# Loading each item's three register values singly, behind another operation

### What is the reference?

```python
def reference(x, src, dst, edge_type_20, edge_type_8, edge_weight1, ...):
    # L0: typed messages, weighted sum by destination
    #   h_all = einsum('ni,rio->nro', x, weight); agg = segment_sum(h_all[src, type] * w, dst); relu
    # L1: relu(x @ W + segment_sum((x @ M)[src], dst))
    # L2: attention with 4 heads: score per edge, segment_max, exp, segment_sum, output by node type
    # L3: two graph convolutions: segment_sum(norm * (x @ W[l])[src], dst) + b[l] + x @ resW + resb, relu
    x = _layernorm(x + L0(x))
    x = _layernorm(x + L1(x))
    x = _layernorm(x + L2(x))
    x = _layernorm(x + L3(x))
    return x
```

### What was edited?

Each load brings three registers for one item in place of eight for two. It stands one item ahead (in the scores on VectorE, behind the reduction over the masked scores), right behind the item's matmuls on TensorE, behind the one-hots on VectorE, behind the weighing on ScalarE. Item 0 is loaded when the object is made, and six sets of registers are kept. The matmuls, vector operations, DMAs and semaphores stay as they are.

```diff
@@ -428,18 +428,20 @@
 class ItemRegisters:
 
 
-    SETS = 4
+    SETS = 6
+    FIELDS = 3
 
     def __init__(self, eng, m, stage):
         self.eng, self.m = eng, m
-        self.sets = [[eng.alloc_register(f"{stage}_item{b}_{r}") for r in range(8)] for b in range(self.SETS)]
+        self.sets = [[eng.alloc_register(f"{stage}_item{b}_{r}") for r in range(self.FIELDS)] for b in range(self.SETS)]
+        self.load(0)
 
     def load(self, i):
-        if i % 2 == 0 and i < ITEMS:
-            self.eng.load(self.sets[i // 2 % self.SETS], self.m.items[0:1, i:i + 2, :].rearrange("p i f -> p (i f)"))
+        if i < ITEMS:
+            self.eng.load(self.sets[i % self.SETS], self.m.items[0:1, i, 0:self.FIELDS])
 
     def take(self, i, field, least, most):
-        return self.eng.snap(self.sets[i // 2 % self.SETS][i % 2 * 4 + field], min_val=least, max_val=most)
+        return self.eng.snap(self.sets[i % self.SETS][field], min_val=least, max_val=most)
 
     def slot(self, i):
         return self.take(i, I_SLOT, 0, 2 * RING - 2)
@@ -623,7 +625,6 @@
             regs = ItemRegisters(pe, m, stage)
             for i in range(ITEMS):
                 k = i % UNROLL
-                regs.load(i)
                 slot = regs.slot(i)
                 pe.wait_ge(onehot_ready, i + 1)
                 pe.wait_ge(added, i + 1)
@@ -632,6 +633,7 @@
                     mm = pe.matmul(bank(m, k, 0, width), m.onehot[:, 2 * k + j, :], window(m.g, slot + j, 0, width),
                                    start=(j == 0), stop=(j == 1))
                 mm.then_inc(multiplied, 1)
+                regs.load(i + 1)
             regs.free()
 
         @block.vector
@@ -783,14 +785,16 @@
                 dve.wait_ge(maxed, i + 1)
                 both = m.ps[:, 4 + 2 * b:6 + 2 * b, :].rearrange("p j (h e) -> p h j e", h=HEADS)
                 nc.vector.tensor_reduce(tmax[:, i % UNROLL, :], both, AX.XY, ALU.max).then_inc(reduced, 1)
+                regs.load(i + 4)
                 dve.wait_ge(reduced, i + 3)
                 dve.wait_ge(maxed, i + UNROLL)
                 nc.vector.tensor_tensor(mx, mx, tmax[:, i % UNROLL, :], ALU.max).then_inc(maxed, 1)
 
             for i in range(ITEMS + 3):
-                regs.load(i)
                 if i < ITEMS:
                     masks(i)
+                if i < 3:
+                    regs.load(i + 1)
                 if 1 <= i <= ITEMS:
                     scores(i - 1)
                 if i >= 3:
```

### What did one profiled run look like?

How to read it: one execution, slowest core, us unless ns; L and a number is a source line. 1 busy time by engine, 2 the same in 40 slices (tenths; PEclk the granted TensorE clock), 3 DMA queues, 4 the chain that set the end, 5 groups by cost and what they waited for, 6 DMA issues and landing times. The chain is left out here.

```text
span 6078.2 us, 64508 instructions
## 1 busy us (share of the span) xinstructions
PE 3651.4 (60%) x11424; PEld 2328.6 (38%) x11424; DVE 2349.1 (39%) x6824; ACT 1165.2 (19%) x3533; POOL 2620.9 (43%) x2745
## 2 busy tenths in 40 slices
PE   5113895555545555995666565688786455555553
PEld 2001343333333333443444444466553333333332
DVE  5100001333423334223777777355554233333334
ACT  1000331000000000222555555344421000010000
POOL 4776003666156660003333331555510666426662
PEclk8556997766767767997787887566678677777676
DMA  2000333333123332223323221344410333212332
GB/s 99 29 29 20 133 143 114 89 88 90 38 83 88 90 88 83 124 124 119 84 83 85 83 86 54 112 127 126 120 47 29 90 88 89 68 60 85 89 90 63
DMA packets 241240, 521.11 MB, mean 86 GB/s; under 512 B 68452, under 2 KB 152838, under 8 KB 227910
## 3 DMA queue, kind: packets, MB, share of 16 engines
q0 software_dynamic: 125120, 309.27, 17.8%
q1 hardware_dynamic: 52002, 150.90, 6.4%
q10 hardware_dynamic: 63844, 57.93, 3.6%
HBM read 385.05 MB, written 132.82 MB: 85 GB/s over the span
## 5 line engine op out<-in xcount | busy, mean ns | idle before, releaser
L466 POOL DMA_INDIRECT gcn_edges_g<-table,rows_i x782 | 740.6, 947 | 812.1 <-ACTq L598 398.7
L632 PE MATMUL ps<-gcn_edges_g,gcn_edges_onehot 128*128 x1760 | 665.6, 537 | 559.2 <-DVE gcn_edges_onehot L659 289.2
L466 POOL DMA_INDIRECT score_g<-table8k,rows_i x391 | 369.7, 946 | 1065.1 <-POOLq L1101 514.1
L667 DVE TENSOR_TENSOR acc<-acc,ps 128x256 f32 (+1 forms) x880 | 368.6, 419 | 995.0 <-PE ps L632 441.2
L632 PEld LDWEIGHTS ps<-gcn_edges_g,gcn_edges_onehot 128*128 128x128 f32 x1760 | 439.0, 265 | 785.5 <-issue 711.7
L246 PE MATMUL ps<-w,xt 128*128 128x512 f32 x1000 | 481.7, 641 | 420.5 <-issue 385.4
L741 ACT ACTIVATE masked<-off,scores 128x128 f32<-128x128 bf16 x1760 | 537.7, 388 | 465.5 <-DVE scores L776 388.3
L466 POOL DMA_INDIRECT rel_g<-table,rows_i x391 | 371.2, 949 | 588.2 <-POOLq L376 381.1
L466 POOL DMA_INDIRECT sum_g<-table8v,rows_i x391 | 377.9, 966 | 350.7 <-SPq L481 170.4
L466 POOL DMA_INDIRECT conv_edges_g<-table,rows_i x391 | 370.5, 947 | 351.9 <-POOLq L973 146.4
L632 PE MATMUL ps<-conv_edges_g,conv_edges_onehot 128*128 x880 | 330.9, 534 | 276.4 <-DVE conv_edges_onehot L659 150.3
(11 more groups left out here) (203 smaller groups left out, 4400.1 us busy)
## 6 DMA issues: line engine op xcount, KB each, us to landing
table<-tb SPq DMA_DIRECT2D x50, 1280.0 KB
score_dst_bc<-dst_rows ACTq DMA_DIRECT2D x220, 128.0 KB
sum_dst_bc<-dst_rows ACTq DMA_DIRECT2D x220, 128.0 KB
table8k<-tb SPq DMA_DIRECT2D x25, 1024.0 KB, 3.9
table8v<-tb SPq DMA_DIRECT2D x25, 1024.0 KB, 4.5
gcn_edges_g<-table,rows_i POOLq DMA_INDIRECT x782
table<-gcn_tb SPq DMA_DIRECT2D x50, 128.0 KB, 1.7
records<-rec,slots POOLq DMA_INDIRECT x391
```

The costliest lines, as they stand in the source:

```text
L466: pool.indirect_dma_start(out=m.g[:, 2 * (p % RING) + j, 0:D], out_offset=None, in_=table, in_offset=bass.IndirectOffsetOnAxis(ap=m.rows_i ...
L632: mm = pe.matmul(bank(m, k, 0, width), m.onehot[:, 2 * k + j, :], window(m.g, slot + j, 0, width), start=(j == 0), stop=(j == 1))
L667: nc.vector.tensor_tensor(acc, acc, bank(m, i % UNROLL, 0, width), ALU.add).then_inc(added, 1)
```

### How fast was the old version?

| what | before |
|---|---|
| time, median of 3 runs | 6072.05 us (6070.48 to 6087.05) |
| profiled execution | 6080.02 us, span 6078.2 us |
| TensorE, matmul busy | 3651.4 us (60%) |
| GpSimd busy | 2620.9 us (43%) |
| VectorE busy | 2349.1 us (39%) |
| ScalarE busy | 1165.2 us (19%) |
| mean granted TensorE clock | 0.744 of full |

### What was expected?

VectorE was taken to bound the scores, the loop of VectorE and TensorE the edge sums, with gathers close behind. Gains of 140, 200 and 30 us, 370 together, took 6072 to 5700 us, range 5560 to 5900.

### What happened to the run time?

Run time went down by 3.5%.

The kernel takes 5867.25 us (median of 8 runs, 5858.74 to 5876.73) in place of 6081.36 us (8 runs beside it): the ratio is 0.965, with a 95% interval of 0.9637 to 0.9663, a gain of 214 us.

The account below looks back on a forecast made before the run.

Parts of the forecast that it names:

- a load of three costs near three eighths of the load of eight: All stages: a load of three registers costs between 0.68 us and 1.8 us, taken near the low end.
- in the scores the load hides under the reduction: Attention scores, VectorE: the load hides under the 1.21 us reduction; 140 us counted of 110 gaps of 1.8 us, 198 us.
- each of four edge sums gains 50 us: Edge sums: gain ends where GpSimd no longer waits for releases, at most 77.8 us each; 50 counted, 200 together.
- 30 us in the attention sum: Attention sum, TensorE nearly always busy: 30 us counted of 110 gaps of 1.55 us, 170 us.
- The strongest way to be slower: Two loads of fixed 1.8 us per two items, little covered in attention and edge sums: about 6200 us; chance of slower 0.07.

### Why was the prediction right in its direction and 167 us too low?

The main cause of the gain is one gap in the attention scores. There VectorE works back to back, and a load of eight registers at the head of every even item left it idle for 1.80 us; with the load behind the reduction the gap is gone. With the scores alone changed the kernel took 5860.35 us beside 6058.19 us, 198 us less, a ratio of 0.9674, while the whole change gives 0.965 (214 us).

- **Forecast: a load of three costs near three eighths of the load of eight.** Right: 725 ns against 1827 ns on VectorE. By itself this is the smaller part: with three registers loaded at the head of every item of the scores, 0.70 us stayed open each time and the gain was 54 us in place of 198.
- **Forecast: in the scores the load hides under the reduction, worth 140 of the 198 us in the gaps, since slow stretches of TensorE's clock or GpSimd would be the next limit.** The mechanism was right, the deduction was not: two items went from 8.90 to 7.02 us, VectorE stays the limit, and the scores alone brought 198 us. The mean granted clock over this stage's gathers rose from 0.79 to 0.95 in place of holding it back.
- **Forecast: each of four edge sums gains 50 us, since the load's gap holds the loop of VectorE and TensorE, and the loop holds the releases that GpSimd waits for (77.8 us in a window of 480 us).** This is the step that failed. With the edge sums alone changed the kernel gained 43 us in place of 200. With the gap gone GpSimd waited as long for releases, 369.3 us in the four stages of the changed kernel and 370.4 before, and the gathers of a stage took 577 to 579 us and 575 to 577 before (567 to 579 us, about 1.46 us a gather, in every kernel that kept SyncE's relay, with the old loads or the new). So the wait was there, but the load was not what it waited for. The time freed on VectorE turned into waits for TensorE's semaphores (the accumulate's waits for "remote" in the four stages rose from 385.2 to 901.5 us), and only the drain behind the last gather got shorter, by some 10 to 15 us a stage.
- **Forecast: 30 us in the attention sum.** Not borne out: its gathers took 647 to 661 us in five traces with the old loads and 662 to 675 us in five with the new ones, and the drain behind them was 16 us shorter in the changed kernel. This stage was not run by itself, and why its gathers are slower is open.
- **The strongest way to be slower, a load of fixed cost,** did not happen: the load went with the number of registers, 220 ns for each of the five that are gone.

So 140 was too small by 58, 200 too large by 157, and the 30 did not come: 370 forecast, 214 measured. That 5867 us still lies between 5560 and 5900 is in part luck, since the two errors are of opposite sign. The two parts run alone make 241 us, 27 more than the whole: in the traces of the kernels before and after the attention sum with its drain is 12 us longer, and the rest is within the half per cent to which runs that did not stand beside each other compare.

What makes the releases late stays open. In the second edge sum of the changed kernel GpSimd's own spacing of 1.25 us makes up some 488 of the 579 us, and about 30 stops, nearly all for releases, the other 91. It is not the loads. It is not the bytes: with half of them (45 GB/s in place of 89, half of the features' sums left out) the gathers took 571 us, as many as in the stage of the same kernel that stayed whole. A relay with some four tenths of SyncE's instructions did not cure it either (5861.65 us), though it also sent releases for two pairs at once and so is no clean test. Four short memsets behind every gather did take the waits for releases away (3.1 us in the four stages), but the gathers still took 569 us, with stops of GpSimd for which the profile names no cause.

### What carries over to other kernels?

Load few registers at a time, and put the load where the engine would stand anyway behind an operation that is longer than the load: most of the gain in the scores (144 of 198 us) came from the place. Count such a gain in full only in a stage where the engine works back to back. Where it runs against a stream of another engine, don't take that engine's waits for releases as room before something shows what they wait for: here the gap on VectorE went, and GpSimd's waits (370.4 and 369.3 us) and pace (about 1.46 us a gather) stayed.

### What did the runs show that was not expected?

Four memsets of about 0.1 us behind every gather, more work for GpSimd, made the kernel faster by 63 us beside the same kernel with one: 5747.32 against 5809.96 us. VectorE's waits for "remote" in the edge sums were 844.2 us with one and 59.3 with four (901.5 us in the changed kernel, which has none), and the drains behind the last gathers were 66.8 us shorter together.

While gathers run, instructions on SyncE stand about 0.71 us apart for stretches (in the changed kernel they start at 5411.93, 5412.65, 5413.36, 5414.07 and 5414.80 us): 320 of its 1311 instructions during the gathers of the second edge sum last about 0.7 us, but only 2 of the 192 between the first sum's last gather and the second's first. In the same stretches VectorE sees TensorE's semaphore late, 4.7 us after the matmul's modelled end in one of them and up to 8 us in others; which path they share with the gathers no run here shows.
